# A spiking layer whose spikes are counted by bf16 identity products on TensorE, with comparison and reset fused and the block loop written out

## The chip, the cores and the metric

The kernel runs on one core of a Trainium2 chip. The metric is the device time of one execution in microseconds, as the median of several runs. In what follows PE is TensorE (PEld its weight loads), DVE is VectorE, ACT is ScalarE, POOL is GpSimd and SP is the engine that issues the DMAs.

## The reference

The reference is a stack of eight different layers over one activation of 2048 tokens by 128 features. Each layer is `x = x + layernorm(layer(layernorm(x)))`. The change is in the fourth layer, a spiking feed-forward:

```python
def _L1_ffn_ref(x, W_fc, W_proj):        # BETA = 0.9, THRESHOLD = 1.0, NUM_STEPS = 5
    h = square(relu(einsum('bsd,fd->bsf', x, W_fc)))      # 128 -> 512 features
    y = einsum('bsf,df->bsd', h, W_proj)                  # 512 -> 128
    def step(mem, _):
        reset = spike_fn(mem - THRESHOLD)                 # spike_fn(u) = (u > 0)
        mem_new = BETA * mem + y - reset * THRESHOLD
        spk = spike_fn(mem_new - THRESHOLD)
        return (mem_new, spk)
    _, spks = scan(step, zeros_like(y), None, length=NUM_STEPS)
    return sum(spks, axis=0) / NUM_STEPS
```

Every element of y is the constant input current of a neuron, whose membrane is followed for five steps; the output is the number of its spikes over five. The kernel leaves the division out and scales the epsilon of the layer norm behind it by 25 instead.

## The kernel before, in words

The activation stays in SBUF for the whole kernel, as 16 tiles of 128 tokens (`M.X`). The layers run one after another, each in a block of code of its own with one program per engine, and a barrier between them. The spiking layer (`spiking_layer`, L1620) goes over four blocks of 512 tokens, as four tiles side by side. The order of the work is written out by hand, engine by engine, with semaphores.

For each block VectorE computes the statistics of the front layer norm (`norm_stats`, L109 to L118), GpSimd raises variance plus epsilon to the power -0.5 (L155), VectorE applies it (L123), TensorE turns the four tiles (L161), and ScalarE copies them into SBUF (L199). The hidden layer is four f32 products of 512 columns (L1660), with a relu on ScalarE (L1688) and a product of relu and input on VectorE (`squares`, L1729). The second product takes 16 f32 matmuls (L1669; the trace counts each f32 matmul twice), and ScalarE copies the sum into SBUF as the current (L1694).

`neurons` (L1731) is the chain of five steps on VectorE. Step 0 is a comparison (L1735), which also starts the count, and a charge of 1.9 times the current (L1736). Each later step is up to three operations, of which each waits for the one before by way of the counter `own`: decay and charge (L1742), subtraction of the former spike (L1744) and comparison with the threshold (L1750). All of them are f32, 128 partitions by 512 elements. GpSimd adds the spikes of steps 1 to 3 to the count in SBUF (L1715), each when VectorE has reported it; VectorE adds the last one (L1755). Then come the statistics of the tail norm (L112), the squares of the next block, the tail norm's application and the addition to the activation (L215), and the front norm of the block after the next. TensorE turns and multiplies the next block's hidden layer while the neurons run, and waits for its squares with the second product.

The blocks are a hardware loop on each engine (`Fori`), with the first or the last blocks written out where they differ: on VectorE and GpSimd blocks 0 and 1 are the loop, on TensorE and ScalarE blocks 1 and 2. Inside a loop, waits compare with a register that grows from block to block.

Of the kernel before, what the change touches and what calls it, by code (L numbers as in the profile page):

```python
# [14 lines left out]
BF16 = mybir.dt.bfloat16  # L15
# [1604 lines left out]
def spiking_layer(nc, M):  # L1620


    with ExitStack() as ctx:
# [14 lines left out]
        s_cnt = S.sem("spike_counted")  # L1638
# [5 lines left out]
        FRONT = 13  # L1644
        PER = 41

        def ahead(eng, body):

            with eng.Fori(0, NB - 2) as i:
                body(i, True, True)  # L1650
            body(NB - 2, True, False)
            body(NB - 1, False, False)

        with nc.Block() as block:
            @block.tensor
            def _(pe):
# [5 lines left out]
                def body(i, more):  # L1662
                    if not (isinstance(i, int) and i == 0):
                        pe.wait_ge(s_cur, i)
# [11 lines left out]
                front.pe(pe, M, 0)  # L1676
                hidden(0)
                body(0, True)
                with pe.Fori(1, NB - 1) as i:
                    body(i, True)  # L1680
                body(NB - 1, False)

            @block.scalar
            def _(act):
# [5 lines left out]
                def body(i, more):  # L1690
                    if not (isinstance(i, int) and i == 0):
# [3 lines left out]
                    if more:  # L1695
                        front.act(act, i + 1)
                        relus(i + 1)

                front.act(act, 0)
                relus(0)  # L1700
                body(0, True)
                with act.Fori(1, NB - 1) as i:
                    body(i, True)
                body(NB - 1, False)

            @block.gpsimd
            def _(pool):
                def body(i, more, more2):
# [7 lines left out]
                    tail.pool(pool, M, i)  # L1716
                    if more2:
                        front.pool(pool, M, i + 2)

                front.pool(pool, M, 0)  # L1720
                front.pool(pool, M, 1)
                ahead(pool, body)

            @block.vector
            def _(dve):
                def squares(i):
# [4 lines left out]
                def neurons(own, i):  # L1731
                    dve.wait_ge(s_cur, i + 1)
                    c = cnt[:, :, :].rearrange("p j f -> p (j f)")
                    m0, m1 = mem[:, 0, :], mem[:, 1, :]
                    own(dve.tensor_scalar(c, cur[:, :], 1.0, None, ALU.is_gt))  # L1735
                    own(dve.scalar_tensor_tensor(m1, cur[:, :], 0.9, cur[:, :], ALU.mult, ALU.add))  # L1736
                    own.wait()
                    dve.sem_inc(s_spk, 1)
                    for n in range(1, STEPS):
                        former = c if n == 1 else spk[:, (n - 1) % 2, :]  # L1740
                        if n > 1:
                            own(dve.scalar_tensor_tensor(m1, m0, 0.9, cur[:, :], ALU.mult, ALU.add))  # L1742
                            own.wait()
                        own(dve.tensor_tensor(m0, m1, former, ALU.subtract))  # L1744
                        own.wait()
                        if n == STEPS - 1:
                            dve.sem_inc(s_used, 1)
                        if n > 2:
                            dve.wait_ge(s_cnt, i * (STEPS - 2) + n - 2)
                        own(dve.tensor_scalar(spk[:, n % 2, :], m0, 1.0, None, ALU.is_gt))  # L1750
                        own.wait()
                        if n < STEPS - 1:
                            dve.sem_inc(s_spk, 1)
                    dve.wait_ge(s_cnt, i * (STEPS - 2) + STEPS - 2)
                    own(dve.tensor_tensor(c, c, spk[:, (STEPS - 1) % 2, :], ALU.add))  # L1755
                    own.wait()
                    dve.sem_inc(tail.y, 1)

                def body(i, more, more2):
                    own = Chain(dve, own_dve, 2 * FRONT + i * PER if not isinstance(i, int) or i < NB - 1  # L1760
                                else 2 * FRONT + i * PER - FRONT)
                    neurons(own, i)
                    tail.stats(dve, M, own, lambda j: cnt[:, j, :], i)
                    if more:
                        squares(i + 1)
                    tail.apply(dve, M, own, lambda j: cnt[:, j, :], i)
                    if more2:
# [1148 lines left out]
```

## Time and profile before

| | us |
|---|---|
| median of 3 runs | 1835.48 (1835.43 to 1835.59) |
| the profiled execution | 1833.62 |
| its span, first to last instruction | 1831.8 |
| the spiking layer in it (from its first statistic to the first operation of the next layer) | 1076.9 to 1180.2 |
| mean granted TensorE clock over the span | 0.828 of full speed |

The profile is of a single execution, which was 1.86 us shorter than the median of the timed runs. Lines named L112 and so on are those of the code above. A duration is that of an instruction by itself; idle time in brackets is the time that the engine stood still before it, with what ended that.

### The profile page before, as it was taken

The page shows a single profiled execution, that of the slowest core. Times are in us where ns is not written, and L with a number is a line of the kernel's source. Part 1 is how long each engine was busy: PE and PEld are TensorE (multiplying, and loading weights), DVE is VectorE, ACT ScalarE, POOL GpSimd, SP SyncE. Part 2 cuts the span into 40 slices and gives each one's busy share as a digit, 9 for nine tenths or more (in the row PEclk, how much of TensorE's full clock was granted, in tenths as well). Part 3 has the DMA queues.
Part 4 walks back from the last instruction along what each step waited for, and adds up shares of the span by engine and source line. Part 5 has one row for each costly group of instructions (what it writes and reads, how often), then busy time and mean ns, then how long its engine had stood idle before and what let it go on. Part 6 is the DMA issues. An engine that isn't in the chain of part 4 may idle for free. (4 is left out here: it accounts for less than half of the span.)

```text
span 1831.8 us, 24744 instructions
## 1 busy us (share of the span) xinstructions
PE 1390.6 (76%) x8546; PEld 781.4 (43%) x8546; DVE 1139.8 (62%) x2952; ACT 569.6 (31%) x975; POOL 408.9 (22%) x424
## 2 busy tenths in 40 slices
PE   5874577699999998799969964278845588778657
PEld 3652233233333222366643333135533377667525
DVE  6995576478889993145542238677746466666544
ACT  2111224366676778322212311001101322222122
POOL 4763312311010010000001112233311132332311
PEclk9885666689999999899989976688875787787769
DMA  3000000000000000100000000000000000000000
GB/s 134 1 1 23 12 13 1 1 1 2 2 2 2 2 2 2 69 1 1 0 1 1 1 0 0 1 0 1 0 1 0 1 0 0 0 0 0 0 1 23
DMA packets 6712, 13.72 MB, mean 7 GB/s; under 512 B 417, under 2 KB 4706, under 8 KB 6242
## 3 DMA queue, kind: packets, MB, share of 16 engines
q1 hardware_dynamic: 6626, 12.60, 1.9%
q8 instruction: 51, 0.84, 0.2%
q14 instruction: 35, 0.29, 0.1%
HBM read 11.36 MB, written 1.05 MB: 7 GB/s over the span
## 5 line engine op out<-in xcount | busy, mean ns | idle before, releaser
L1100 DVE TENSOR_REDUCE l1b_max_parts<-l1b_ring 128x1 f32<-128x512 f32 (+3 forms) x640 | 349.6, 604 | 62.3 <-PE l1b_ring L958 34.7
L1058 ACT ACTIVATE l1b_probs<-l1b_stP 128x1024 f32<-128x1024 f32 (+3 forms) x320 | 269.6, 894 | 114.9 <-PE l1b_stP L971 71.2
L954 PE MATMUL l1b_ring<-l_kT,l_qT 64*128 64x512 bf16 (+3 forms) x640 | 197.4, 391 | 29.3 <-DVE l1b_max_parts L1100 18.8
L971 PE MATMUL l1b_stP<-l_qT,l_kT 64*128 64x512 bf16 (+3 forms) x640 | 148.4, 388 | 13.5 <-DMA l_qT<-l1b_neg_max_rows 10.3
L988 PE MATMUL l1b_oP<-l1b_probs,l_v_ones 128*9 128x512 f32 (+3 forms) x1280 | 154.8, 558 | 0.0
L954 PEld LDWEIGHTS l1b_ring<-l_kT,l_qT 64*128 64x128 bf16 x640 | 52.4, 96 | 199.5 <-DVE l1b_max_parts L1100 163.2
L1183 POOL TENSOR_TENSOR l1b_reciprocal<-l1b_o_tokens,l1b_minus_one 128x16 f32<-128x16 f32 x16 | 46.9, 2931 | 285.6 <-ACT l1b_o_tokens L1067 285.6
L503 POOL TENSOR_TENSOR l_prod<-l_pr,l_kv 128x2048 f32<-128x2048 f32 x16 | 87.4, 5469 | 26.6 <-ACT l_pr L453 26.6
L1434 DVE TENSOR_TENSOR l1d_act<-l1d_silu,l1d_vP 128x512 f32<-128x512 f32 x64 | 43.7, 687 | 76.7 <-ACT l1d_silu L1364 75.3
L161 PE MATMUL l_front_bank<-weights,l_front_out 128*128 128x128 f32 x80 | 17.1, 352 | 81.8 <-DVEq L183 81.8
L390 PE MATMUL l_scP<-l_prod,weights 128*128 128x256 f32 x256 | 72.3, 446 | 6.6 <-DVE l_prod L524 6.6
L1364 ACT ACTIVATE l1d_silu<-l1d_gP 128x512 f32<-128x512 f32 x64 | 38.2, 597 | 114.6 <-PE l1d_vP L1334 114.6
L390 PEld LDWEIGHTS l_scP<-l_prod,weights 128*128 128x128 f32 x256 | 59.0, 231 | 22.2 <-DVE l_prod L524 7.3
L1333 PE MATMUL l1d_gP<-l1d_hT,l_expert_weights 128*128 128x512 f32 x128 | 67.6, 610 | 0.0
L524 DVE TENSOR_TENSOR l_prod<-l_qkvP,l_kv 128x2048 f32<-128x2048 f32 x16 | 61.9, 3870 | 7.0 <-ACT l_kv L445 7.0
L1334 PE MATMUL l1d_vP<-l1d_hT,l_expert_weights 128*128 128x512 f32 x128 | 66.3, 599 | 0.0
L1324 PEld LDWEIGHTS l1d_yP<-l_expert_weights,l1d_act 128*128 128x128 f32 x512 | 59.3, 192 | 5.7 <-issue 5.7
L971 PEld LDWEIGHTS l1b_stP<-l_qT,l_kT 64*128 64x128 bf16 x640 | 41.2, 98 | 45.6 <-ACT l1b_probs L1058 27.3
L1324 PE MATMUL l1d_yP<-l_expert_weights,l1d_act 128*128 128x128 f32 x512 | 59.6, 275 | 0.0
L2045 POOL TENSOR_TENSOR l_prod<-l_q,l_state 128x512 f32<-128x512 f32 x32 | 40.9, 1278 | 83.5 <-DVE l_state L2124 83.5
L2583 ACT COPY l6b_E<-l6b_etP 128x128 f32<-128x128 f32 x64 | 17.0, 265 | 133.4 <-PE l6b_etP L2545 133.4
L957 PE MATMUL l1b_ring<-causal 64*128 64x128 bf16 x256 | 57.1, 249 | 0.0
(412 smaller groups left out, 2860.7 us busy)
## 6 DMA issues: line engine op xcount, KB each, us to landing
weights<-in_w_dram SPq DMA_DIRECT2D x1, 2759.0 KB, 12.4
l1b_angles<-in_angles_dram SPq DMA_DIRECT2D x4, 512.0 KB, 4.4
l_expert_weights<-in_experts_w_dram SPq DMA_DIRECT2D x1, 2048.0 KB, 8.5
l_qT<-l1b_neg_max_rows SPq DMA_DIRECT2D x64, 3.0 KB
l_expert_weights<-in_experts_w_dram SPq DMA_DIRECT2D x1, 1024.0 KB, 10.5
out_dram<-x SPq DMA_DIRECT2D x1, 1024.0 KB, 4.5
weights<-in_w_dram SPq DMA_DIRECT2D x1, 963.0 KB, 14.1
x<-in_x_dram SPq DMA_DIRECT2D x1, 768.0 KB, 5.9
```

Of the source, the lines that this page charges most:

```text
L390: last = pe.matmul(scP[n % 2][:, :], M.eye, prod[:, n % NPROD, d, :], start=d == 0, stop=d == D - 1)
L503: pool.tensor_tensor(p2, e, v, ALU.mult).then_inc(s_pv, 1)
L524: dve.tensor_tensor(prod[:, n % NPROD, :, :].rearrange("p d (h g) -> p d h g", h=H), q.rearrange("p d (h a) -> p d h a", a=1).broadcast_to ...
L954: last = pe.matmul(scP[:, 0:w], M.QT[half, g, h // 2, t * P:(t + 1) * P], M.KT[half, g, h // 2, c * BL:c * BL + w], start=True, stop=c < qc)
L957: pe.matmul(scP[:, w - P:w], M.causal[half, 2 * P:3 * P], M.causal[half, 0:P], start=False, stop=False)
L971: last = pe.matmul(stP[p][:, h, r * P:BL], M.KT[half, g, p, kt * P:(kt + 1) * P], M.QT[half, g, p, qc * BL + r * P:(qc + 1) * BL], start=T ...
L988: last = pe.matmul(oP[32 * j:32 * j + D + 1, r * P:BL], M.V[:, kt, g * GH + j, :], PT[:, n % PROBS, j, r * P:BL], start=(kt == 0), stop=(k ...
L1058: act.activation(PT[:, e % PROBS, 2 * p:2 * p + 2, r * P:BL], stP[p][:, :, r * P:BL], ACT.Exp, scale=float(1.0 / np.sqrt(np.float32(D)))). ...
L1100: dve.tensor_reduce(mx[:, c, t % TB, h:h + 1], source(it)[:, 0:score_width(t, c)], AX.X, ALU.max).then_inc(s_free["D"], 1)
L1324: last = pe.matmul(yP[e % 2][:, j, :], a[:, e % 2, c, j * P:(j + 1) * P], M.E[:, WV + (e * FC + c) * P:WV + (e * FC + c + 1) * P], start=( ...
L1333: pe.matmul(gP[n % 2][:, :], wv(e * 2 * FF + c * P), hT[:, :], start=True, stop=True)
L1334: pe.matmul(vP[n % 2][:, :], wv(e * 2 * FF + FF + c * P), hT[:, :], start=True, stop=True).then_inc(s_gP, 1)
```

## The change

- The spikes are kept in bf16, in a buffer for each of the five steps, and are no longer added by GpSimd and VectorE. TensorE adds them up in a PSUM bank (`countP`): five products of the identity matrix in bf16 with a step's spikes, each as soon as the spike is there. They stand in TensorE's program behind the next block's turns and hidden products. The tail norm reads the count from PSUM.
- VectorE keeps the negated membrane. One fused operation per step compares it with the threshold and subtracts the charge, so `minus = (minus < -1) - charge`; a second one makes the next charge, `-0.9 * minus + current`. The comparison that writes the spike stands behind them and reports its end itself; no later VectorE operation waits for it.
- The loops of the layer are written out for all four blocks on each engine, so that all waits are on constants.
- The current is given back behind the charge of step 3.

```diff
+        cntP = S.ps("countP", [P, TB, P])
...
-        mem = S.sb("membrane", [P, 2, BL])
-        spk = S.sb("spike", [P, 2, BL])
-        cnt = S.sb("count", [P, TB, P])
+        charge = S.sb("charge", [P, BL])
+        minus = S.sb("minus_membrane", [P, BL])
+        spk = S.sb("spike", [P, STEPS, BL], BF16)
...
@@ tensor
+                def counts(i):
+                    for n in range(STEPS):
+                        pe.wait_ge(s_spk, i * STEPS + n + 1)
+                        last = pe.matmul(cntP[:, :, :].rearrange("p j f -> p (j f)"), M.eyeb[:, :], spk[:, n, :],
+                                         start=n == 0, stop=n == STEPS - 1)
+                    last.then_inc(tail.y, 1)
+
+                front.pe(pe, M, 0)
+                hidden(0)
+                for i in range(NB):
+                    if i > 0:
                         pe.wait_ge(s_cur, i)
                     for c in range(FC):
                         pe.wait_ge(s_a, i * FC + c + 1)
...
                     last.then_inc(s_y, 1)
-                    if more:
+                    if i + 1 < NB:
                         front.pe(pe, M, i + 1)
                         hidden(i + 1)
+                    counts(i)
@@ gpsimd
-                    c = cnt[:, :, :].rearrange("p j f -> p (j f)")
-                    for n in range(1, STEPS - 1):
-                        pool.wait_ge(s_spk, i * (STEPS - 1) + n + 1)
-                        if n >= 2:
-                            pool.wait_ge(s_cnt, i * (STEPS - 2) + n - 1)
-                        pool.tensor_tensor(c, c, spk[:, n % 2, :], ALU.add).then_inc(s_cnt, 1)
...
+                for i in range(NB):
+                    tail.pool(pool, M, i)
+                    if i + 2 < NB:
+                        front.pool(pool, M, i + 2)
@@ vector
+                def neurons(i):
                     dve.wait_ge(s_cur, i + 1)
...
+                    own(dve.scalar_tensor_tensor(charge[:, :], cur[:, :], 0.9, cur[:, :], ALU.mult, ALU.add))
+                    dve.tensor_scalar(spk[:, 0, :], cur[:, :], 1.0, None, ALU.is_gt).then_inc(s_spk, 1)
                     for n in range(1, STEPS):
...
                         own.wait()
+                        if n == 1:
+                            own(dve.scalar_tensor_tensor(minus[:, :], cur[:, :], 1.0, charge[:, :], ALU.is_gt, ALU.subtract))
+                        else:
+                            own(dve.scalar_tensor_tensor(minus[:, :], minus[:, :], -1.0, charge[:, :], ALU.is_lt, ALU.subtract))
                         own.wait()
                         if n < STEPS - 1:
...
+                            own(dve.scalar_tensor_tensor(charge[:, :], minus[:, :], -0.9, cur[:, :], ALU.mult, ALU.add))
+                        if n == STEPS - 2:
+                            own.wait()
+                            dve.sem_inc(s_used, 1)
+                        dve.tensor_scalar(spk[:, n, :], minus[:, :], -1.0, None, ALU.is_lt).then_inc(s_spk, 1)
...
+                for i in range(NB):
+                    neurons(i)
+                    tail.stats(dve, M, own, lambda j: cntP[:, j, :], i)
+                    if i + 1 < NB:
+                        squares(i + 1)
+                    tail.apply(dve, M, own, lambda j: cntP[:, j, :], i)
+                    if i + 2 < NB:
+                        front.stats(dve, M, own, i + 2)
+                        front.apply(dve, M, own, i + 2, after=i + 2)
```

## Rows read from the trace of the kernel before

**Rows 1.** Page, part 1: busy us, share, instructions of each engine.
```profile
PE 1390.6 (76%) x8546; PEld 781.4 (43%) x8546; DVE 1139.8 (62%) x2952; ACT 569.6 (31%) x975; POOL 408.9 (22%) x424
```

**Rows 2.** Windows: stretch, length, busy us by engine (PE, PEld, DVE, ACT, POOL), PEclk.
```profile
1076.90:1180.20 103.30, 45.59 (x176) 31.52 (x176) 78.59 (x188) 14.24 (x24) 25.15 (x20) 0.70 0.00 0
1088.60:1093.90 5.30, 3.72 (x33) 3.53 (x31) 3.77 (x16) 1.18 (x2) 1.01 (x1) 1.00 0.00 0
1109.30:1115.80 6.50, 6.45 (x32) 6.26 (x32) 4.90 (x18) 0.00 (x0) 1.15 (x2) 0.58 0.00 1
```

**Rows 3.** Grouped lines, spiking layer: count | busy us, mean ns | idle before.
```profile
L1742 DVE SCALAR_TENSOR_TENSOR l_membrane<-l_membrane,l_current 128x512 f32<-128x512 f32 x12 | 17.2, 1431 | 1.8 <-DVE l_spike L1750 0.3
L1744 DVE TENSOR_TENSOR l_membrane<-l_membrane,l_spike 128x512 f32<-128x512 f32 x12 | 12.1, 1005 | 0.4
```

**Rows 4.** Timeline, neurons of block 0: start us, us, engine, line, [idle before].
```profile
1094.19 0.43 DVE L1735 TENSOR_SCALAR l_count<-l_current 128x512 f32<-128x512 f32 x1 [0.32 <-DVE l_front_out L123]
1094.54 0.69 DVE L1736 SCALAR_TENSOR_TENSOR l_membrane<-l_current 128x512 f32<-128x512 f32 x1
1095.37 0.69 DVE L1744 TENSOR_TENSOR l_membrane<-l_membrane,l_count 128x512 f32<-128x512 f32 x1
1096.10 0.43 DVE L1750 TENSOR_SCALAR l_spike<-l_membrane 128x512 f32<-128x512 f32 x1
1096.66 1.27 POOL L1715 TENSOR_TENSOR l_count<-l_count,l_spike 128x512 f32<-128x512 f32 x1 [4.01 <-DVEq L1753]
1096.67 1.81 DVE L1742 SCALAR_TENSOR_TENSOR l_membrane<-l_membrane,l_current 128x512 f32<-128x512 f32 x1
1099.81 0.69 DVE L1742 SCALAR_TENSOR_TENSOR l_membrane<-l_membrane,l_current 128x512 f32<-128x512 f32 x1
1099.89 1.73 POOL L1715 TENSOR_TENSOR l_count<-l_count,l_spike 128x512 f32<-128x512 f32 x1 [1.96 <-DVEq L1753]
1100.54 1.63 DVE L1744 TENSOR_TENSOR l_membrane<-l_membrane,l_spike 128x512 f32<-128x512 f32 x1
1106.85 0.87 DVE L112 BATCH_NORM_STATS2 l_tail_st<-l_count 128x6 f32<-128x128 f32 x4
```

**Rows 5.** Timeline, before the last block's neurons: squares, second product, current.
```profile
1155.12 2.48 DVE L1729 TENSOR_TENSOR l_act<-l_relu,l_hP 128x512 f32<-128x512 f32 x4
1155.95 5.35 PE L1669 MATMUL l_yP<-weights,l_act 128*128 128x128 f32 x32 [8.67 <-DVE l_act L1729]
1161.40 0.58 ACT L1694 COPY l_current<-l_yP 128x512 f32<-128x512 f32 x1 [13.49 <-PE l_yP L1669]
1162.02 0.43 DVE L1735 TENSOR_SCALAR l_count<-l_current 128x512 f32<-128x512 f32 x1 [2.67 <-ACT l_current L1694]
```

**Rows 6.** Grouped lines of the whole span: operations with bf16.
```profile
L291 DVE CAST eyeb<-weights 128x128 bf16<-128x128 f32 x1 | 0.2, 226 | 3.5 <-DMA rows<-in_rows_dram 3.5
L1137 DVE CAST l_qT<-l1b_ring 128x512 bf16<-128x512 f32 x32 | 22.1, 692 | 38.1 <-PE l1b_ring L940 38.0
L954 PE MATMUL l1b_ring<-l_kT,l_qT 64*128 64x512 bf16 x448 | 150.4, 420 | 14.9 <-DVE l1b_max_parts L1100 11.9 <-ACT l1b_neg_max_rows L1050 0.4 <-ACT l1b_hT L1029 0.3
```

**Rows 7.** Timeline: hidden products before block 0's and in block 1's neurons.
```profile
1082.65 6.10 PE L1660 MATMUL l_hP<-l_hT,weights 128*128 128x512 f32 x8 [0.68 <-ACT l_hT L199]
1118.45 5.27 PE L1660 MATMUL l_hP<-l_hT,weights 128*128 128x512 f32 x8 [0.68 <-ACT l_hT L199]
```

**Rows 8.** Timeline: tail normalisation from SBUF, its add, and from PSUM.
```profile
1110.97 1.11 DVE L123 TENSOR_SCALAR l_tail_out<-l_count,l_tail_mv,l_tail_rstd 128x128 f32<-128x128 f32 x4
1112.25 0.69 DVE L215 TENSOR_TENSOR x<-x,l_tail_out 128x512 f32 x1 [0.16 <-DVE l_tail_out L123]
1823.85 1.36 DVE L123 TENSOR_SCALAR l_tail_out<-l_yP,l_tail_mv,l_tail_rstd 128x128 f32<-128x128 f32 x4 [1.18 <-POOL l_tail_rstd L155]
```

**Rows 9.** Timeline: first operation behind a loop's back edge, two layers.
```profile
1117.64 0.43 DVE L1735 TENSOR_SCALAR l_count<-l_current 128x512 f32<-128x512 f32 x1 [0.63 <-DVE l_front_out L123]
1797.05 0.87 DVE L112 BATCH_NORM_STATS2 l_front_st<-x 128x6 f32 x4 [1.19 <-issue]
```

More of the change, by code:

```diff
@@ L1671, in body @@
                     last.then_inc(s_y, 1)
-                    if more:
+                    if i + 1 < NB:
                         front.pe(pe, M, i + 1)
                         hidden(i + 1)
[L1676 to L1681, printed above, removed]
+                    counts(i)
             @block.scalar
@@ L1688, in relus @@
                         act.activation(r[:, c, :], hP[c][:, :], ACT.Relu).then_inc(s_r, 1)
-                def body(i, more):
-                    if not (isinstance(i, int) and i == 0):
+                front.act(act, 0)
+                relus(0)
+                for i in range(NB):
+                    if i > 0:
                         act.wait_ge(s_used, i)
@@ L1694, in body @@
                     act.copy(cur[:, :], yP[:, :, :].rearrange("p j f -> p (j f)")).then_inc(s_cur, 1)
-                    if more:
+                    if i + 1 < NB:
                         front.act(act, i + 1)
                         relus(i + 1)
[L1699 to L1704, printed above, removed]
             @block.gpsimd
             def _(pool):
-                def body(i, more, more2):
-                    c = cnt[:, :, :].rearrange("p j f -> p (j f)")
-                    for n in range(1, STEPS - 1):
-                        pool.wait_ge(s_spk, i * (STEPS - 1) + n + 1)
-                        if n >= 2:
-                            pool.wait_ge(s_cnt, i * (STEPS - 2) + n - 1)
-                        pool.tensor_tensor(c, c, spk[:, n % 2, :], ALU.add).then_inc(s_cnt, 1)
-                    tail.pool(pool, M, i)
-                    if more2:
-                        front.pool(pool, M, i + 2)
                 front.pool(pool, M, 0)
                 front.pool(pool, M, 1)
-                ahead(pool, body)
+                for i in range(NB):
+                    tail.pool(pool, M, i)
+                    if i + 2 < NB:
+                        front.pool(pool, M, i + 2)
             @block.vector
             def _(dve):
+                own = Chain(dve, own_dve)
                 def squares(i):
@@ L1729, in squares @@
                         dve.tensor_tensor(a[:, c, :], r[:, c, :], hP[c][:, :], ALU.mult).then_inc(s_a, 1)
-                def neurons(own, i):
+                def neurons(i):
                     dve.wait_ge(s_cur, i + 1)
[L1733 to L1738, printed above, removed]
-                    for n in range(1, STEPS):
[L1740 to L1744, printed above, removed]
-                        own.wait()
[L1746 to L1750, printed above, removed]
@@ L1751, in neurons @@
                         own.wait()
                         if n < STEPS - 1:
[L1753 to L1767, printed above, removed]
-                        front.stats(dve, M, own, i + 2)
-                        front.apply(dve, M, own, i + 2, after=i + 2)
-                    assert own.n == PER - (0 if more2 else FRONT), own.n
@@ L1772, in _ @@
-                own = Chain(dve, own_dve)
+                            own(dve.scalar_tensor_tensor(charge[:, :], minus[:, :], -0.9, cur[:, :], ALU.mult, ALU.add))
[3 more added lines that the diff above has]
+                        dve.tensor_scalar(spk[:, n, :], minus[:, :], -1.0, None, ALU.is_lt).then_inc(s_spk, 1)
                 front.dve(dve, M, own, 0)
@@ L1776, in _ @@
                 front.apply(dve, M, own, 1, after=1)
-                assert own.n == 2 * FRONT
-                ahead(dve, body)
+                for i in range(NB):
+                    neurons(i)
+                    tail.stats(dve, M, own, lambda j: cntP[:, j, :], i)
+                    if i + 1 < NB:
+                        squares(i + 1)
[3 more added lines that the diff above has]
+                        front.apply(dve, M, own, i + 2, after=i + 2)
 def last_layer(nc, M):
```

10 lines of the change are left out of this document (removed).

## The prediction

> **What bounds the kernel now.** I read the page first. TensorE is busy for 76% of the span and VectorE for 62% [rows 1], but that averages over eight layers, so I went to the stretch of the spiking layer, 1076.9 to 1180.2 us: of its 103.3 us VectorE is busy 78.59, TensorE 45.59 and GpSimd 25.15 [rows 2]. There VectorE is the bound. The next view is the grouped lines of that stretch. The membrane update at L1742 takes 1431 ns on average and the reset at L1744 1005 ns, though both are 512-element operations of the kind that takes 0.69 us elsewhere [rows 3]. The timeline of block 0 shows why the averages are high. Three GpSimd additions per block (L1715) run beside them, twelve in all: the L1742 that starts 0.01 us after a GpSimd addition lasts 1.81 us, one without an addition under it lasts 0.69, and the L1744 that overlaps an addition lasts 1.63 [rows 4]. Over the layer this stretching is 12 x (1.431 - 0.69) + 12 x (1.005 - 0.69) = 12.7 us, all on the path, since each step of the neuron loop waits for the one before.
>
> From the first comparison (1094.19) to the first statistic of the tail (1106.85) one block's neurons take 12.66 us [rows 4]. Only before the last block does VectorE wait for something else: 2.67 us for the copied current, behind the 5.35 us of the second product [rows 5].
>
> **The change part by part.**
>
> *Neurons.* Removed: three GpSimd additions per block, one VectorE addition, and the wait of every later step for its comparison. Added: eight fused two-tensor operations (four of them compare and subtract at once), five comparisons that write bf16, five products with the identity. I build the new chain from distances between starts. A comparison followed by an operation that doesn't need it: 1094.54 - 1094.19 = 0.35. A two-tensor operation followed by one that waits for it: 1096.10 - 1095.37 = 0.73; with a separate semaphore increment between, 1095.37 - 1094.54 = 0.83 [rows 4]. A two-tensor operation followed by an independent one: four squares in 2.48 us, so (2.48 - 0.69) / 3 = 0.60 [rows 5]. Start: charge 0.60, comparison 0.35, together 0.95. Steps 1 and 2: membrane 0.73, charge 0.60, comparison 0.35, 1.68 each. Step 3 has the wait and the increment for the current buffer behind its charge: 0.73 + 0.83 + 0.35 = 1.91. Step 4: 0.73 + 0.43 = 1.16. Sum 0.95 + 3.36 + 1.91 + 1.16 = 7.38 us to the last spike. Then 0.1 until TensorE starts (the first square ends near 1155.81, the product starts at 1155.95), the last product 0.39, and 0.04 until VectorE goes on (as from the copy's end at 1161.98 to 1162.02) [rows 5]. That is 7.91 us in place of 12.66: 4.75 less per block, **19.0** in four.
>
> Three prices in this are not in the trace. A comparison from f32 to bf16: the f32 one takes 0.43 [rows 4]; a cast of 128 f32 elements in SBUF to bf16 takes 226 ns, and one of 512 elements out of PSUM 692 [rows 6]. These are the two ends, 0.23 and 0.69. I take 0.43, as input and operation are those of the f32 comparison. At 0.69 the four blocks cost 4 x 5 x 0.26 = 5.2 more. A fused compare-and-subtract: between the 0.69 of the multiply-and-add form and the 1.81 of the stretched one; I take 0.69, the nearest row. A bf16 product 128 deep and 512 wide: the 64-deep one averages 420 ns over a mix of clocks [rows 6], the f32 one of 512 columns is 5.27 / 8 = 0.66 [rows 7]; I take, as estimates, 0.39 (a little under that average) for one at the upper clock and 0.6 at the lower, and 0.2 to 0.45 from one to the next when several stand in a row.
>
> The trace bears on this with two rows: 0.43 us for 512 f32 elements [rows 4] and 226 ns for the 128 cast to bf16 [rows 6] differ by 0.53 ns per element, half of the 1.2 ns per element between the two casts [rows 6]; so the narrower output seems to change nothing. Which rate a mixed comparison gets is told by the Trainium skill, "VectorE: DVE Perf Modes", section "What auto-detection actually checks": two elements per cycle when one source and the destination are both in SBUF, whatever their types, and four only when all tensors are 16-bit. The two rows agree with two for f32 in and bf16 out; had all tensors counted as 16-bit, the time would be some 2.6 us lower (20 x 0.13).
>
> *Products in TensorE's queue.* They stand behind the next block's hidden products. In block 1 the neurons start at 1117.64 and the hidden products end at 1118.45 + 5.27, 6.08 us later; four waiting count products of about 0.3 then end at 7.3, just before the last spike reaches TensorE at 7.48. When hidden products start at the lower clock they take 6.10 [rows 7], the four end at about 8.1, and the block pays 0.6. Only blocks 1 and 2 are at risk; with the lower clock for the last block's products I take **-1.0** (0 to -3).
>
> *Tail from PSUM.* Four normalising operations take 1.36 us from PSUM and 1.11 from SBUF [rows 8]. In blocks 0, 1 and 3 that is on the path: **-0.75**; in block 2 the wait for the current covers it.
>
> *Second product.* The one of block 0, right behind hidden products, ran in 3.72 us at a granted clock of 1.00; the next one, after a long idle, at 0.58 and 6.45 [rows 2]. The last block's took 5.35 after 8.67 us of idle [rows 5]. The count products shorten that idle to about 2.5 us, so it may run at the upper of the two levels (2.4 GHz, not 1.2). Only before the last block is it last on the path: **+1.0** (0 to 1.6). Before blocks 0 and 1 VectorE's own front norm is what the neurons follow, not the current [rows 4, 9], and it stays the later one.
>
> *Loops written out.* At the back edge VectorE waits 0.63 instead of 0.32 [rows 4, 9], and the looped add at L215 begins 0.16 after the operation before it [rows 8], where a wait on constants costs 0.04: 0.31 + 2 x 0.12, and about as much at the other register waits of two blocks: **+0.8**. The longer code costs nothing I can see; fetches have rows of their own only as "issue" waits.
>
> *GpSimd* now holds only the two small powers per block; nothing waits behind it. The current buffer is released earlier, which nobody needs.
>
> Sum: 19.0 - 1.0 - 0.75 + 1.0 + 0.8 = 19.05 us off the profiled execution of 1833.62, that is 1814.6. The median of the timed runs is 1.86 above it, so against that median, 1835.48 - 19.05 = **1816.4**.
>
> **The rivals.**
>
> *The comparison writes bf16 at one element per cycle* (the PSUM cast's 692 ns): 5.2 us less gain, 1821.6. For it: no row with f32 in SBUF, 512 elements and bf16 out. Against: the 226 ns cast, too short for it.
>
> *TensorE becomes last.* If every block's hidden products fall to the lower clock and the count products queue behind them, that is 0.9 us in three blocks (2.7, not 1.0), 0.2 more for each of the four last products (0.8), and no gain of 1.0 on the second product: 3.5 us less, 1820. For it: the second product now ends sooner and leaves a longer idle before the transposes. Against: in block 1, where the clock is mixed, the four still end before the last spike.
>
> *The fused compare is the slow thing, or two-tensor operations stay slow without GpSimd.* At 1.8 us for four of eight per block: 16 x 1.1 = 17.6 us back, 1834: no change. Against it: unstretched rows of 0.69 in the same block [rows 4].
>
> *Slower: displaced loops.* The written-out code moves the loops of the later layers to other places in the program. In the last layer one back edge already costs VectorE 1.19 us with no releaser but issue [rows 9]. From 17 more such edges on the path the gain of 19.05 is gone; at 20 the time is 1835.48 - 19.05 + 23.8 = 1840. Against it: this is the only such wait of VectorE in the whole trace, and the later layers would need all their loops to fall badly. The Trainium skill, "Runtime: NRT & Kernel Launch", section "Instruction fetch mechanics", says that a taken branch whose target is out of the fetch window forces a fetch before execution goes on; by that rule such edges are possible, and the removed loops could give back more than my 0.8, but the layer's own back edge shows 0.3 only.
>
> **How the numbers follow.** Forecast 0.80, slow bf16 comparison 0.07, TensorE last 0.08, no change 0.02, slower 0.02, and 0.01 for rest. The forecast's own range, from the ends of its terms (products 0 to -3, second product 0 to 1.6, loops 0 to 1.2, later layers' clock 1 either way), is 1813 to 1820. The range is drawn to 1821 to hold the second rival and most of the first: 1813 to 1821. A run of this kernel tells 0.2%, 3.7 us, from no change: faster 0.96, same 0.02, slower 0.02.
>
> **What would show it.** Right: the layer's stretch shrinks by about 19 us; all two-tensor operations of the neurons at 0.69; bf16 comparisons at 0.43; from the first neuron operation to the tail's first statistic about 7.9 us; the last block's second product under 5 us; no 1.2 us GpSimd additions. Wrong: comparisons at 0.69, compare-and-subtract over 0.8, VectorE idle over 1 us before the tail's statistics with a count product as its releaser, or the layer shorter by 19 us and the whole not, which would put the loss into later layers.

## The result, and the profile after

| | before | after |
|---|---|---|
| median of the runs, us | 1835.53 (1835.43 to 1835.65, 4 runs) | 1814.78 (1814.1 to 1815.3, 4 runs) |
| ratio, 95% interval | | 0.9887 (0.987 to 0.9904) |
| the profiled execution, us | 1833.62 | 1815.1 |
| its span, us | 1831.8 | 1813.3 |
| the spiking layer in it, us | 103.31 | 81.92 |

The kernel is 20.75 us faster, where 19.05 was forecast. Page, part 1, of the kernel after; against [rows 1] DVE has lost 16.6 us and POOL 17.0, and PE has gained 5.0:

```profile
PE 1395.6 (77%) x8566; PEld 781.4 (43%) x8566; DVE 1123.2 (62%) x2948; ACT 569.6 (31%) x975; POOL 391.9 (22%) x412
```

Windows of the kernel after (stretch, length, busy us of PE, PEld, DVE, ACT, POOL, then PEclk): the spiking layer, and then the second products of blocks 1, 2 and 3 (blocks are counted from 0).

```profile
1078.89:1160.81 81.92, 48.05 (x196) 30.41 (x196) 62.06 (x184) 14.28 (x25) 8.05 (x8) 0.79 0.00 0
1106.20:1111.80 5.60, 5.44 (x32) 5.28 (x32) 5.11 (x18) 0.00 (x0) 0.33 (x2) 0.70 0.00 0
1124.30:1131.10 6.80, 6.69 (x32) 6.53 (x32) 5.29 (x19) 0.00 (x0) 1.26 (x2) 0.55 0.01 2
1142.40:1146.40 4.00, 3.81 (x32) 3.65 (x32) 3.72 (x8) 0.00 (x0) 0.27 (x1) 1.00 0.00 0
```

VectorE's busy time in the layer falls from 78.59 [rows 2] to 62.06, and GpSimd's from 25.15 to 8.05: eight small powers are left. Grouped lines of the layer in the kernel after (count | busy us, mean ns | idle before, releaser), which answer to [rows 3]:

```profile
L1725 DVE SCALAR_TENSOR_TENSOR l_charge<-l_minus_membrane,l_current 128x512 f32<-128x512 f32 x12 | 8.3, 692 | 0.4
L1722 DVE SCALAR_TENSOR_TENSOR l_minus_membrane<-l_minus_membrane,l_charge 128x512 f32<-128x512 f32 x12 | 8.2, 684 | 0.0
L1656 PE MATMUL l_countP<-l_spike,eyeb 128*128 128x512 bf16 x20 | 7.0, 417 | 8.8 <-DVE l_spike L1729 7.0 <-DVE l_spike L1716 1.8
L1729 DVE TENSOR_SCALAR l_spike<-l_minus_membrane 128x512 bf16<-128x512 f32 x16 | 6.8, 423 | 0.7
L123 DVE TENSOR_SCALAR l_tail_out<-l_countP,l_tail_mv,l_tail_rstd 128x128 f32<-128x128 f32 x16 | 5.4, 402 | 1.2 <-POOL l_tail_rstd L155 1.2
L112 DVE BATCH_NORM_STATS2 l_tail_st<-l_countP 128x6 f32<-128x128 f32 x16 | 3.6, 285 | 2.2 <-PE l_countP L1656 2.2
```

The charge takes 692 ns instead of 1431, compare-and-subtract 684 instead of 1005, and the comparison into bf16 423. Over the whole layer VectorE waits 2.2 us for a count product. Timeline of the kernel after, first the neurons of block 0 (part), which answer to [rows 4], then the second products of blocks 1 and 2, what stands before the last block, which answers to [rows 5], and the end of the last block's neurons; between them the hidden products under the neurons of blocks 1 and 2:

```profile
1095.98 0.69 DVE L1715 SCALAR_TENSOR_TENSOR l_charge<-l_current 128x512 f32<-128x512 f32 x1 [0.16 <-DVE l_front_out L123]
1096.59 0.42 DVE L1716 TENSOR_SCALAR l_spike<-l_current 128x512 bf16<-128x512 f32 x1
1096.92 0.68 DVE L1720 SCALAR_TENSOR_TENSOR l_minus_membrane<-l_current,l_charge 128x512 f32<-128x512 f32 x1
1097.64 0.69 DVE L1725 SCALAR_TENSOR_TENSOR l_charge<-l_minus_membrane,l_current 128x512 f32<-128x512 f32 x1
1098.25 0.42 DVE L1729 TENSOR_SCALAR l_spike<-l_minus_membrane 128x512 bf16<-128x512 f32 x1
...
1102.87 0.43 DVE L1729 TENSOR_SCALAR l_spike<-l_minus_membrane 128x512 bf16<-128x512 f32 x1
1103.35 0.39 PE L1656 MATMUL l_countP<-l_spike,eyeb 128*128 128x512 bf16 x1 [0.67 <-DVE l_spike L1729]
1103.78 0.89 DVE L112 BATCH_NORM_STATS2 l_tail_st<-l_countP 128x6 f32<-128x128 f32 x4 [0.48 <-PE l_countP L1656]
...
1106.27 5.44 PE L1669 MATMUL l_yP<-weights,l_act 128*128 128x128 f32 x32 [2.53 <-DVE l_act L1711]
1107.84 1.36 DVE L123 TENSOR_SCALAR l_tail_out<-l_countP,l_tail_mv,l_tail_rstd 128x128 f32<-128x128 f32 x4
...
1115.38 3.70 PE L1651 MATMUL l_hP<-l_hT,weights 128*128 128x512 f32 x8 [0.67 <-ACT l_hT L199]
...
1124.39 6.69 PE L1669 MATMUL l_yP<-weights,l_act 128*128 128x128 f32 x32 [2.53 <-DVE l_act L1711]
...
1133.49 5.40 PE L1651 MATMUL l_hP<-l_hT,weights 128*128 128x512 f32 x8 [0.67 <-ACT l_hT L199]
...
1142.50 3.81 PE L1669 MATMUL l_yP<-weights,l_act 128*128 128x128 f32 x32 [2.53 <-DVE l_act L1711]
1146.40 0.58 ACT L1690 COPY l_current<-l_yP 128x512 f32<-128x512 f32 x1 [6.88 <-PE l_yP L1669]
1147.02 0.69 DVE L1715 SCALAR_TENSOR_TENSOR l_charge<-l_current 128x512 f32<-128x512 f32 x1 [0.87 <-ACT l_current L1690]
...
1154.40 0.61 PE L1656 MATMUL l_countP<-l_spike,eyeb 128*128 128x512 bf16 x1 [0.45 <-DVE l_spike L1729]
1155.04 0.89 DVE L112 BATCH_NORM_STATS2 l_tail_st<-l_countP 128x6 f32<-128x128 f32 x4 [0.70 <-PE l_countP L1656]
```

From the first operation to the tail's first statistic, block 0 takes 1103.78 - 1095.98 = 7.80 us, where it took 12.66. The four blocks take 7.80, 7.80, 7.81 and 8.02.

Span against span, the gain is 18.5 us: 21.4 in the spiking layer, less 1.9 in the layers ahead of it and 1.0 in those behind. The 1.9 is scatter. The spiking layer starts at 1076.96 in the profile of before and at 1078.89 in that of after; a second profile of the kernel before has it at 1078.34, and those of the other ten kernels, with the same code ahead of it, anywhere from 1076.4 to 1078.9.

### The profile page after: what moved, and what is told of

It is laid out like the page before. It is cut to its first block and busy times, and to the rows that moved or that the text cites. A ratio compares the mean times of both kernels' runs of the same rounds, so it can differ in the third digit from the quotient of the medians.

```text
span 1813.3 us, 24614 instructions
## 1 busy us (share of the span) xinstructions
PE 1395.6 (77%) x8566; PEld 781.4 (43%) x8566; DVE 1123.2 (62%) x2948; ACT 569.6 (31%) x975; POOL 391.9 (22%) x412
## 5 line engine op out<-in xcount | busy, mean ns | idle before, releaser
L155 POOL TENSOR_TENSOR l_tail_rstd<-l_tail_mv,mhalf 128x4 f32<-128x4 f32 x20 | 20.1, 1007 | 175.8 <-DVEq L142 175.8
```

## The experiments

Each kernel was timed against the kernel before in the same set of runs, whose medians were 1834.32, 1834.67 and 1833.68 in the three sets. "Layer" is the spiking layer in that kernel's own profile; neuron times of a block run from its first operation to the tail's first statistic. The layer is the surer measure of an edit: the start of the layer scatters by 2.5 us, and the unchanged layers behind it differ between kernels by some 3 us, as told under the change with its loops kept.

| kernel | median, us (range, runs) | ratio (95%) | layer, us |
|---|---|---|---|
| before, again | 1834.98 (1 run) | | 103.30 |
| loops_out | 1838.01 (1835.21 to 1839.25, 11) | 1.0017 (1.0008 to 1.0026) | 102.65 |
| loops_out_dve_pool | 1834.31 (1832.78 to 1835.66, 10) | 1.0001 (0.9991 to 1.001) | 102.66 |
| loops_out_pe_act | 1836.82 (1835.54 to 1839.22, 9) | 1.0019 (1.0009 to 1.0029) | 103.29 |
| loops_out_pe_count | 1820.77 (1820.26 to 1821.52, 5) | 0.9926 (0.9912 to 0.9939) | 88.94 |
| after_pool_adds | 1824.86 (1824.27 to 1825.38, 4) | 0.9946 (0.9931 to 0.9962) | 95.05 |
| after_f32_spikes | 1820.26 (1820.0 to 1821.05, 4) | 0.9926 (0.9909 to 0.9943) | 91.57 |
| after_compare_first | 1815.98 (1815.6 to 1816.36, 4) | 0.9902 (0.9885 to 0.9918) | 85.06 |
| after_loops | 1814.32 (1814.12 to 1814.4, 4) | 0.9892 (0.9876 to 0.9909) | 84.39 |
| early_square | 1810.24 (1809.44 to 1812.07, 4) | 0.9874 (0.9857 to 0.989) | 81.04 |
| early_square_mixed | 1810.73 (1809.84 to 1811.54, 4) | 0.9872 (0.9856 to 0.9888) | 81.05 |

### The kernel before, again

> The kernel before, profiled once more. Its first profiled execution took 1833.62 us, 1.9 less than the timed runs, and its first three layers ended at 1076.9 us where the changed kernel's end at 1078.9 although their code is the same. If that is scatter from one execution to the next, this profile shows the spiking layer at 103.3 to 103.6 us again and the layers ahead of it at another end (1077 to 1079). If the changed code displaces something, they end at 1076.9 again.

One run, 1834.98 us; the layers ahead end at 1078.34 us instead of 1076.96, and the layer takes 103.30 us against 103.31. So the end of the layers ahead scatters from one execution to the next, and the layer's length is steady.

### Loops written out, nothing else (before, changed)

```diff
-            with eng.Fori(0, NB - 2) as i:
-                body(i, True, True)
-            body(NB - 2, True, False)
-            body(NB - 1, False, False)
+            for i in range(NB):
+                body(i, i + 1 < NB, i + 2 < NB)
...
-                with pe.Fori(1, NB - 1) as i:
+                for i in range(1, NB - 1):
```

and the same on ScalarE.

> The kernel before with the spiking layer's block loops written out on every engine, nothing else. Theory (loops are a small term): 0.8 us less, 1834.7, the layer 0.8 shorter. Rival (the loops are much of the gain, by fetches at their back edges): 3 us less or more, 1832.5 or under.

The layer shrinks by 0.65 us, near the 0.8 of the theory, but the whole is 0.17% slower, which neither the theory nor the rival had. VectorE's waits before the neurons fall from 0.32, 0.63 and 0.31 us [rows 4, 9] to 0.15 each, 0.81 in all, and those at L215 and behind it by 0.5 more; the last block's second product gives 0.58 back (5.93 us instead of 5.35). What is lost stands far behind the layer, in the stage with the answers, where a second pass is skipped by a branch. TensorE's first product behind it, in the timeline of loops_out:

```profile
1744.34 2.05 PE L2760 MATMUL l6c_qP<-l_hT_all,weights 128*128 128x512 f32 x2 [7.71 <-PEq L94]
```

and in that of the kernel before:

```profile
1741.22 2.04 PE L2762 MATMUL l6c_qP<-l_hT_all,weights 128*128 128x512 f32 x2 [4.64 <-PEq L94]
```

TensorE waits 3.1 us longer there, in code that the edit only moves. Each engine has a branch over the skipped pass between these products and the ones ahead, and a barrier of all engines (L94) follows it. The row puts the wait down to TensorE's sequencer at that barrier; which of the two, or which engine, takes the time is not shown. Two more kernels ask whose moved code it is.

### Loops written out on VectorE and GpSimd alone, and on TensorE and ScalarE alone

The edit of loops_out, its first hunk alone (loops_out_dve_pool), and the rest alone (loops_out_pe_act).

> The kernel before with the loops written out on VectorE and GpSimd alone. loops_out was 3 us slower than the kernel before because the jump over the skipped second pass of the test-time MLP took 7.7 us in place of 4.6 until TensorE's next product. Theory (the wait comes from where VectorE's or GpSimd's code lies): 7.7 here, 1836.5 to 1838.5. Rival (it is TensorE's or ScalarE's code): 4.6 here, and 1834 to 1835.

> The kernel before with the loops written out on TensorE and ScalarE alone. Theory (VectorE's or GpSimd's code is what is displaced): the jump takes 4.6 us as in the kernel before, and 1834 to 1835. Rival (TensorE's or ScalarE's): 7.7, and 1837 to 1838.5. If both kernels show 4.6, it takes both displacements, or the wait does not hang on the place of the code.

The same product in loops_out_dve_pool:

```profile
1741.48 2.05 PE L2760 MATMUL l6c_qP<-l_hT_all,weights 128*128 128x512 f32 x2 [4.65 <-PEq L94]
```

and in loops_out_pe_act:

```profile
1743.34 2.05 PE L2762 MATMUL l6c_qP<-l_hT_all,weights 128*128 128x512 f32 x2 [7.33 <-PEq L94]
```

The theory put on record, which had the cost on VectorE's and GpSimd's side, falls, and its rival stands. VectorE's and GpSimd's loops carry the gain inside the layer (102.66) and don't touch the later wait, but the layers behind take 0.7 us more, and the time is the same; TensorE's and ScalarE's gain nothing (103.29) and make the later wait. Which of these two it is was not tried. In the kernel after, the wait is 4.6 again, though its loops are written out too. That it depends on where the code comes to lie is the likely reading, and it is not shown. The Trainium skill, "Runtime: NRT & Kernel Launch", section "Instruction fetch mechanics", says that a taken branch to a target outside the fetch window makes the engine wait for a fetch. A wait that changes by 3.1 us when only code ahead of it changes agrees with that; no run shows the fetch itself.

### PE counts, old order of the chain (loops_out, changed)

```diff
-                    c = cnt[:, :, :].rearrange("p j f -> p (j f)")
-                    for n in range(1, STEPS - 1):
-                        pool.wait_ge(s_spk, i * (STEPS - 1) + n + 1)
...
+                        own(dve.tensor_scalar(spk[:, n, :], m0, 1.0, None, ALU.is_gt))
                         own.wait()
+                        dve.sem_inc(s_spk, 1)
```

with `counts`, the bf16 spikes and the tail from PSUM as in the change; comparison, charge and subtraction stay three operations that wait for each other.

> As loops_out, and the spikes in bf16 counted by the identity products on TensorE, but VectorE's order kept: every step's comparison on the chain. GpSimd adds nothing. Theory (the additions stretch VectorE's operations by 12.7 us in all): neurons 9.2 us per block in place of 12.66, so 13.8 less, 0.75 back for the tail from PSUM, some 1 for the second product: 1820 to 1822, all two-tensor operations at 0.69. Rival (the stretching is a wait inside VectorE's own chain and the fused order is what removes it): only the last addition goes, 2 to 4 us less than loops_out, 1831 to 1833.

The layer falls from 102.65 to 88.94 us: 13.7. Neurons take 9.06, 9.43, 9.06 and 9.28 us (in the second block one operation starts 0.37 us late; why is not known). Grouped lines of this kernel:

```profile
L1741 DVE TENSOR_TENSOR l_membrane<-l_membrane,l_spike 128x512 f32<-128x512 f32 x16 | 11.1, 692 | 1.0
L1739 DVE SCALAR_TENSOR_TENSOR l_membrane<-l_membrane,l_current 128x512 f32<-128x512 f32 x12 | 8.3, 692 | 2.1 <-DVE l_spike L1745 0.5
```

Without the additions on GpSimd the stretched operations [rows 3] are at 692 ns, with the old form and order, so the theory stands and the rival, 2 to 4 us, falls. The 13.7 us are not the stretching alone: VectorE's own last addition of a block (L1755) is gone as well. What is left to the fused order is 88.94 - 81.92 = 7.0 us.

### The additions back on GpSimd, unused (after, changed)

```diff
+                    for n in range(1, STEPS - 1):
+                        pool.wait_ge(s_spk, i * STEPS + n + 1)
+                        pool.wait_ge(s_extra, i * (STEPS - 2) + n)
+                        pool.tensor_tensor(extra[:, 0, :], extra[:, 0, :], extra[:, 1, :], ALU.add).then_inc(s_extra, 1)
```

GpSimd adds two buffers of its own, three times per block at the times of the old additions; nobody waits for these sums or reads them.

> The changed kernel with three f32 additions of 128x512 per block put back on GpSimd, on tiles that nothing else uses, each started by a spike as before; VectorE waits for none of them. Theory (a GpSimd addition blocks VectorE operations with two SBUF inputs while it runs, without any dependence): about 1.0 us each on the chain, 12 in all, 1826 to 1828, with membrane operations of 1.6 to 1.8 us. Rival (the old stretching came from dependences or from sharing the count tile): unchanged, 1814 to 1816, and all at 0.69.

The layer takes 13.1 us more than that of the kernel after. The time rises by 10.1 only, less than the theory had, since the layers behind are 2.9 us shorter here. Timeline of block 0 in this kernel, and the second product before the last block:

```profile
1101.38 1.64 POOL L1706 TENSOR_TENSOR l_extra<-l_extra 128x512 f32<-128x512 f32 x1 [0.96 <-DVE l_spike L1736]
1101.94 1.63 DVE L1732 SCALAR_TENSOR_TENSOR l_charge<-l_minus_membrane,l_current 128x512 f32<-128x512 f32 x1
...
1104.22 1.64 POOL L1706 TENSOR_TENSOR l_extra<-l_extra 128x512 f32<-128x512 f32 x1 [1.20 <-DVE l_spike L1736]
1104.78 1.37 DVE L1736 TENSOR_SCALAR l_spike<-l_minus_membrane 128x512 bf16<-128x512 f32 x1
...
1151.47 5.17 PE L1671 MATMUL l_yP<-weights,l_act 128*128 128x128 f32 x32 [2.53 <-DVE l_act L1718]
```

The charge that starts under an addition takes 1.63 us and ends 0.55 after it; even the comparison, which reads one tensor, takes 1.37 instead of 0.43. VectorE waits for none of these additions, so the stretching comes from the additions running at the same time. The Trainium skill, "SBUF — State Buffer", section "SBUF: two separate sides", says that VectorE and GpSimd share one pair of ports, which one of them holds for a whole instruction while the other stands still; it counts VectorE operations with two SBUF inputs and those in a two-port mode. Both rows agree with that.

The stretching is not all of the 13.1 us. Neurons take 10.63, 10.86, 10.86 and 10.85 us, 11.8 more than in the kernel after, of which 0.4 is last count products of 0.61 us instead of 0.39. The other 1.4 is VectorE's wait for the last current, behind a second product of 5.17 us instead of 3.81. That leaves some 11.3 us for twelve additions, 0.9 each.

### The spikes in f32 (after, changed)

```diff
-        spk = S.sb("spike", [P, STEPS, BL], BF16)
+        spk = S.sb("spike", [P, STEPS, BL])
...
-                        last = pe.matmul(cntP[:, :, :].rearrange("p j f -> p (j f)"), M.eyeb[:, :], spk[:, n, :],
+                        last = pe.matmul(cntP[:, :, :].rearrange("p j f -> p (j f)"), M.eye, spk[:, n, :],
```

> The changed kernel with f32 spikes and f32 identity products. Theory (bf16 matters on TensorE alone): comparisons stay at 0.42 to 0.43; a count product takes two passes, the last about 1.0 instead of 0.39, and in blocks 0 to 2 the first four queue behind the hidden products, so that VectorE waits 0.6 to 1.6 longer per block: 4 to 6 us, 1819 to 1821. Rival (the bf16 output makes the comparison cheap): comparisons of 0.6 or more, and the time above 1823.

Grouped lines of this kernel:

```profile
L1656 PE MATMUL l_countP<-l_spike,weights 128*128 128x512 f32 x40 | 18.9, 605 | 3.6 <-DVE l_spike L1729 1.9 <-DVE l_spike L1716 1.8
L1729 DVE TENSOR_SCALAR l_spike<-l_minus_membrane 128x512 f32<-128x512 f32 x16 | 6.8, 423 | 0.7
L112 DVE BATCH_NORM_STATS2 l_tail_st<-l_countP 128x6 f32<-128x128 f32 x16 | 3.6, 286 | 11.8 <-PE l_countP L1656 11.8
```

The comparison takes 423 ns into either type, so bf16 is worth nothing on VectorE. It is worth 5.5 us of the time and 9.65 us of the layer on TensorE: in f32 the trace has 40 count matmuls instead of 20, and VectorE waits 11.8 us for them instead of 2.2. That difference, 9.6, is all that the layer loses (91.57 - 81.92 = 9.65). The theory's mechanism holds, but it took the waits too low: they grow by 1.5, 3.1, 4.5 and 0.5 us in the four blocks, where it had up to 1.6. Its 1819 to 1821 came true by luck, since in this profile the layers behind are 2.8 us shorter than in that of the kernel after and those ahead 1.6.

### The comparison ahead of the charge (after, changed)

```diff
+                        dve.tensor_scalar(spk[:, n, :], minus[:, :], -1.0, None, ALU.is_lt).then_inc(s_spk, 1)
                         if n < STEPS - 1:
+                            dve.wait_ge(s_spk, i * STEPS + n + 1)
                             own(dve.scalar_tensor_tensor(charge[:, :], minus[:, :], -0.9, cur[:, :], ALU.mult, ALU.add))
...
-                        dve.tensor_scalar(spk[:, n, :], minus[:, :], -1.0, None, ALU.is_lt).then_inc(s_spk, 1)
```

> The changed kernel with each step's comparison moved ahead of the next charge, which now waits for it: the comparison is on the chain again, everything else as in the changed kernel (1814.8). Theory (the two distances do it): steps 1 and 2 grow from 1.68 to 0.73 + 0.47 + 0.73 = 1.93, step 3 from 1.91 to 2.03, 0.6 per block, 2.5 in all: 1817.3. Rival (the comparison off the chain is most of the 7.0 us that separate this kernel from loops_out_pe_count, 1.76 per block): 1820 or more.

Neurons take 8.42, 8.43, 9.09 and 8.65 us: 0.62 more in an undisturbed block. In block 2, where the hidden products took 6.57 us at a lower clock, the tail waits 1.14 for the counts, which adds 0.66. In the whole layer that is 3.1 us; the time is only 1.2 longer, as the layers ahead are 2.5 shorter in this profile. The theory's 2.5 came in the neurons; the rival, which put most of the 7.0 us on the comparison, falls. So of the fused order's gain some 2.5 us in four blocks come from the place of the comparison, behind operations that don't need it. VectorE runs 13 operations in a block's neurons in the kernel after and in loops_out_pe_count alike, so the fused order's gain is in waits and not in fewer operations; the other 2.9 us that it gains in the neurons are not split further.

### The change with its loops kept (after, changed)

The `Fori` loops of the kernel before, round the new bodies.

> The changed kernel with the block loops of the kernel before put back on all engines. Theory (loops cost what loops_out gained inside the layer, 0.65): layer 82.6 to 82.9 instead of 81.9, and 1815.3 to 1815.8 in all if the later layers stay as they are. Rival (writing out displaces the later layers' code and loses there, as in loops_out, where the last-but-one layer is 3.1 us longer): the jump ahead of that layer's answer stage waits 4.7 us as in the kernel before, or 7.8 as in loops_out; then 1818 or more.

The layer takes 2.5 us more, not 0.65: VectorE waits 0.32, 0.63 and 0.31 before the neurons as in the kernel before, and in block 2 the counts are late by 1.1. Without these the loops cost 1.4. The rival falls too, since the wait ahead of the answer stage is 4.37. Timeline of that block:

```profile
1134.00 6.64 PE L1660 MATMUL l_hP<-l_hT,weights 128*128 128x512 f32 x8 [0.68 <-ACT l_hT L199]
...
1140.48 1.24 PE L1665 MATMUL l_countP<-l_spike,eyeb 128*128 128x512 bf16 x5
...
1141.76 0.89 DVE L112 BATCH_NORM_STATS2 l_tail_st<-l_countP 128x6 f32<-128x128 f32 x4 [1.60 <-PE l_countP L1665]
```

Yet the time is the same as with the loops written out, 1814.32 against 1814.78. The two layers behind the spiking one took 183.35 and 60.21 us here and 184.64 and 61.57 in the kernel after: the 2.6 us come back there, in code that neither kernel touches. Among all kernels run these two layers took 182.6 to 184.9 and 60.2 to 61.8. This is no scatter from one execution to the next: both profiles of the kernel before have 183.8 and 61.84. In the profiles TensorE's granted clock moves with them (0.64 over the second layer in five kernels, 0.58 in the others), but what sets it was not separated.

### One square ahead of the tail's statistics (after, changed)

```diff
-                        if n == STEPS - 2:
-                            own.wait()
-                            dve.sem_inc(s_used, 1)
...
+                    dve.sem_inc(s_used, 1)
...
+                    if i + 1 < NB:
+                        squares(i + 1, range(1))
...
-                        squares(i + 1)
+                        squares(i + 1, range(1, FC))
```

VectorE does the first square of the next block while the last count product runs, and the release of the current moves behind the neurons.

> The changed kernel with two further moves: the current is given back behind the last comparison, without a wait of its own behind step 3's charge, and the next block's first square stands ahead of the tail's statistics, where VectorE waits 0.48 us for the last count product. Theory: 0.23 less in four blocks, 0.6 less in three, and the second product before the last block starts 1.7 us earlier, so that its 0.87 us of waiting goes: 0.9 + 1.8 + 0.5, about 3.2 in all, 1811.6. Rival (the square delays the statistics by as much as it saves, since it can't end before the product does): 0.9 only, 1813.9.

This is the fastest kernel, 1810.24 us; its runs don't overlap with those of the kernel after, though the two ratios' intervals do. In block 0 the square fills the wait. In block 1 the hidden products took 6.27 us, and the counts are late again. Timeline of block 1:

```profile
1112.86 6.27 PE L1651 MATMUL l_hP<-l_hT,weights 128*128 128x512 f32 x8 [0.68 <-ACT l_hT L199]
...
1118.96 1.24 PE L1656 MATMUL l_countP<-l_spike,eyeb 128*128 128x512 bf16 x5
...
1120.24 0.89 DVE L112 BATCH_NORM_STATS2 l_tail_st<-l_countP 128x6 f32<-128x128 f32 x4 [1.41 <-PE l_countP L1656]
```

Only 0.88 us of the gain lie in the spiking layer (81.04 against 81.92). Of the 5.5 us between the two spans, 2.8 lie in the two layers behind it and 2.1 ahead of it, in unchanged code. So the edit itself is shown to be worth about 0.9 us, not the theory's 3.2; why the two layers behind are shorter stays open. The 0.9 is the rival's number but not its mechanism: block 0 gains 0.8 and block 1 loses 0.7 by the late counts.

### Counts among the hidden products (early_square, changed)

```diff
+                        if i > 0 and 0 < c:
+                            counts(i - 1, range(c - 1, c))
...
-                    counts(i)
+                    counts(i, range(FC - 1 if i + 1 < NB else 0, STEPS))
```

The first three count products stand between the next block's four hidden products.

> early_square with the count products of steps 0 to 2 set between the four hidden products in TensorE's program, not behind them. Theory (the 1.41 us that VectorE waited in block 1 of early_square is the count products' queue behind hidden products at the lower clock): the waits before the tail's statistics fall to 0.7 or less in every block, 0.5 to 1.4 us less, 1808.8 to 1809.7. Rival (TensorE's waits for spikes now hold the hidden products back, and ScalarE's relus and the squares come late): squares wait for relus, same time or 1 to 2 us more.

Timeline of block 1:

```profile
1120.89 0.81 PE L1658 MATMUL l_countP<-l_spike,eyeb 128*128 128x512 bf16 x3
...
1121.73 0.89 DVE L112 BATCH_NORM_STATS2 l_tail_st<-l_countP 128x6 f32<-128x128 f32 x4 [1.40 <-PE l_countP L1658]
```

The wait is 1.40 us, as it was (1.41), and the layer 81.05 against 81.04: the theory that the order in TensorE's queue makes the wait falls. TensorE works without a break from the first hidden product to the last count, so the wait is set by how much work stands there and at which clock, whatever its order.

## Why the prediction was right

The two sides of the forecast's sum, in us gained; the layer's 103.31 - 81.92 = 21.39 is split by the distances in the two timelines:

| term | forecast | measured |
|---|---|---|
| neurons, without waits in TensorE's queue | 19.0 | 19.56 |
| count products in TensorE's queue | -1.0 | -0.22 |
| tail from PSUM | -0.75 | -0.75 |
| second product before the last block | 1.0 | 1.54 |
| loops written out (measured: what the other terms leave) | 0.8 | 1.26 |
| sum, in the layer | 19.05 | 21.39 |

- *Neurons.* Before, the four blocks took 12.66, 12.66, 12.73 and 12.72, together 50.77; after, 31.43. The forecast had 7.91 for a block and the undisturbed ones took 7.80. Fused operations took 0.69 as forecast, charge to comparison 0.61 where 0.60 was taken, comparison to the next operation 0.33 where 0.35 was. The chain built from distances between starts was right to 0.11 us. The split by experiments: 13.7 us for the additions off GpSimd, with the counting on TensorE, 7.0 for the fused order (5.4 of it in the neurons, 1.6 from the last second product, which took 5.44 us in loops_out_pe_count).
- *A row misread.* The prediction takes the L1742 at 1099.81 for one without an addition under it. It overlaps the addition that starts at 1099.89 [rows 4]. VectorE's operation started first there and kept its 0.69 us, and the addition took 1.73 instead of 1.27: of the two, the one that starts second is the one that is stretched. The sum doesn't hang on this row, as L1736 and the first L1744 of the block have no addition under them and take 0.69.
- *bf16 comparison.* 423 ns, as taken. The rule that the prediction quotes from the Trainium skill, "VectorE: DVE Perf Modes", section "What auto-detection actually checks", agrees: the same 423 into f32 and into bf16.
- *Products in the queue.* The mechanism is real and was sized too high for this kernel. In the profile after, blocks 1 and 2 pay nothing: the hidden products under their neurons took 3.70 and 5.40 us, not 6.10. The 0.22 is the last block's count product at 0.61 instead of 0.39; the estimates for it, 0.6 and 0.39, were right. In kernels whose hidden products ran at 6.27 to 6.64 it appears, as a wait of 1.14 to 1.60 instead of 0.48, 0.7 to 1.1 more, where the prediction said 0.6.
- *Tail from PSUM.* 1.36 against 1.11 per block [rows 8], as forecast.
- *Second product.* 3.81 us instead of 5.35 [rows 5], so the gain came; its reason holds in part only. The idle before it is 2.53 us, as forecast, but it is the same 2.53 before those of blocks 1 and 2, which were granted 0.70 and 0.55 and took 5.44 and 6.69. A short idle alone does not secure the upper level, and the prediction's reason does not tell the one product that counts from the other two: its gain is in part luck. Behind the same 2.53 us this last product took 5.44 in loops_out_pe_count and 5.17 in after_pool_adds.
- *Loops written out.* VectorE's waits account for 0.81 before the neurons, 0.5 at L215 and the statistics behind it. The forecast took 0.31 for one and 0.12 for the others; all fell to 0.16 or less. The change with its loops kept gives 1.4 for the same thing.
- *Displaced loops*, the rival on the slow side, has a small likeness: 3.1 us ahead of one product in loops_out, behind a branch and a barrier in code that was only moved. The kernel after doesn't show it. Where the prediction says that fetches show only as "issue" waits, part 3 of the page also has a DMA queue named instruction: 51 packets before and 52 after.

In the layer the measured terms exceed the forecast's by 2.34 us; the layers behind took 1.0 us longer (0.86 in the next one, 0.4 in a later one, 0.27 less between them). That leaves 1.3 of the 1.6 us between 1816.4 and 1814.78, and the rest is less than the scatter ahead of the layer. That the total came so near is in part luck. The 1.86 us between the profile and the median of before are scatter too: in the three later sets that kernel's median is 1833.7 to 1834.7, about 1 us under the 1835.48 that the forecast starts from. Neither the slow bf16 comparison, nor TensorE as the bound, nor a slow fused compare is seen.

## What to carry to other kernels

Before an addition is given to an idle GpSimd, look in the grouped lines for VectorE operations above their shortest time and in the timeline for what runs under them: in after_pool_adds twelve additions stretch VectorE's operations by some 11 us although nobody waits for them. A chain on one engine is priced well from distances between starts, dependent and independent ones apart, and an operation that the chain doesn't need belongs behind one that it does. Count work moved to TensorE at both levels of its clock, since the room behind other products goes when those run at the lower one.

## What the runs showed that was not expected

- A skipped branch and a barrier in untouched code held TensorE for 7.71 or 4.65 us, with nothing but other code ahead of it: the 3.1 us between them are as much as many an edit is worth.
- Writing out TensorE's and ScalarE's loops gained nothing inside the layer (103.29 against 103.31); VectorE's and GpSimd's, of which VectorE's stand on the path, gained 0.65 there.
- A single-source comparison of 0.43 us took 1.37 beside a GpSimd addition.
- Second products behind the same 2.53 us of idle took 3.81, 5.44 or 6.69 us, at a granted clock of 1.00, 0.70 or 0.55.
- The unchanged layers behind the spiking one are up to 3 us longer or shorter by the kernel ahead of them, with TensorE's granted clock, and the same for one kernel profiled twice.
